# Expert products in f16 high and low parts, with weights split ahead of time

## The edit

During the first cross attention, SyncE loads the weights of all eight experts in 24 pieces, POOL writes each as a high f16 part (a copy) and a low f16 part (the f32 value minus the high part), and SyncE stores both to a new tensor in HBM. In the expert stage the tiles' weights come from there, in the same number of bytes. Each f32 product becomes three f16 products (high x high, high x low, low x high): for the rows of a tile and its hidden rows ScalarE takes the high part out of PSUM and VectorE the low part. The hidden rows are padded with zeros to 768 columns. The rows are gathered four tiles ahead in place of three, and on TensorE and ScalarE the turning of the rows after next comes ahead of the second half of up and of the gate. Left out of the diff below: the gathers' and turns' indices (3 and `s % 3` become 4 and `s % 4`), and the declarations of the new HBM tensor and its semaphores.

```diff
@@ -725,10 +725,13 @@
         stream_dma(sp, n, context_pieces(n, layer)[2:])
         if layer == 0:
             load_moe(sp, n)
+            load_experts(sp, n)

     @block.gpsimd
     def _(pool):
         stream_split(pool, n, context_pieces(n, layer)[2:])
+        if layer == 0:
+            cut_experts(pool, n)

     @block.tensor
     def _(pe):
@@ -1138,6 +1141,44 @@
     sp.dma_start(n.lower[:], n.ins["lower"]).then_inc(n.w_router, 16)
     sp.dma_start(n.plan[:], n.ins["plan"]).then_inc(n.w_router, 16)
     sp.dma_start(n.before[:], n.ins["before"]).then_inc(n.w_router, 16)
+
+
+MOE_PARTS = ((0, UP // 2), (UP // 2, UP // 2), (UP, DOWN))
+
+
+def moe_chunk(n, i):
+
+    e, part = divmod(i, 3)
+    first, width = MOE_PARTS[part]
+    raw = n.arena_a[0][:, :].bitcast(F32)[:, i % 2 * DOWN:i % 2 * DOWN + width]
+    cut = n.arena_a[1][:, i % 2 * 2 * DOWN:i % 2 * 2 * DOWN + 2 * width]
+    return (n.ins["moe"][e, :, first:first + width], raw, cut, n.moe16[e, :, 2 * first:2 * first + 2 * width], width)
+
+
+def load_experts(sp, n):
+
+    for i in range(3 * NE + 2):
+        if i >= 2:
+            _, _, cut, rows, _ = moe_chunk(n, i - 2)
+            sp.wait_ge(n.moe_cut, i - 1)
+            sp.dma_start(rows, cut).then_inc(n.moe_stored[i % 2], 16)
+        if i < 3 * NE:
+            source, raw, _, _, _ = moe_chunk(n, i)
+            sp.dma_start(raw, source).then_inc(n.moe_landed[i % 2], 16)
+
+
+def cut_experts(pool, n):
+
+    for i in range(3 * NE):
+        _, raw, cut, _, width = moe_chunk(n, i)
+        pool.wait_ge(n.moe_landed[i % 2], 16 * (i // 2 + 1))
+        if i >= 2:
+            pool.wait_ge(n.moe_stored[i % 2], 16 * (i // 2))
+        pool.drain()
+        n.nc.gpsimd.tensor_copy(cut[:, 0:width], raw)
+        pool.drain()
+        n.nc.gpsimd.tensor_tensor(cut[:, width:2 * width], raw, cut[:, 0:width], ALU.subtract) \
+            .then_inc(n.moe_cut, 1)


 def linear_pieces(n):
@@ -1185,21 +1226,21 @@
     target = sb("target", [SLOTS, TILES], I32)
     share = sb("share", [TOK, 2, NB])
     extra = [sb(f"extra{j}", [P, UP + DOWN]) for j in range(2)]
-    w = [a[:, 0:2 * (UP + DOWN)].bitcast(F32) for a in n.arena_a] + [z[:] for z in extra]
-    w_up = [z[:, 0:UP].rearrange("p (k m) -> p k m", k=KD) for z in w]
-    w_down = [z[:, UP:].rearrange("p (c d) -> p c d", d=D) for z in w]
-    xg = sb("xg", [SLOTS, 3, D])
-    xgT = sb("xgT", [P, 2, KD, SLOTS])
+    w = [a[:, 0:2 * (UP + DOWN)] for a in n.arena_a] + [z[:, :].bitcast(F16) for z in extra]
+    w_up = [z[:, 0:2 * UP].rearrange("p (k z m) -> p k z m", k=KD, z=2) for z in w]
+    w_down = [z[:, 2 * UP:].rearrange("p (z c d) -> p z c d", z=2, d=D) for z in w]
+    xg = sb("xg", [SLOTS, 4, D])
+    xgT = [sb(f"xgT{j}", [P, 2, KD, SLOTS], F16) for j in range(2)]
     th = sb("th", [SLOTS, HID])
     u = sb("u", [SLOTS, HID])
-    hid = sb("hid", [SLOTS, 2, HID])
-    hidT = sb("hidT", [P, 6, SLOTS])
+    hid = sb("hid", [SLOTS, 2, 6 * P])
+    hidT = [sb(f"hidT{j}", [P, 6, SLOTS], F16) for j in range(2)]
     out = sb("out", [SLOTS, 2, D])
     pair = extra[0][0:TOK, 0:2 * NB * D].rearrange("p (r b d) -> p r b d", r=2, b=NB)
     y = extra[1][0:TOK, 0:NB * D].rearrange("p (b d) -> p b d", b=NB)
     router = [sb(f"router{j}", [P, KD, NE], F16) for j in range(2)]
     S = lambda s: sem["m_" + s]
-    gathered = [S(f"gathered{j}") for j in range(3)]
+    gathered = [S(f"gathered{j}") for j in range(4)]
     stored = [S(f"stored{j}") for j in range(2)]
     up_in = [S(f"up_in{j}") for j in range(4)]
     down_in = [S(f"down_in{j}") for j in range(4)]
@@ -1225,15 +1266,17 @@
         stream_dma(sp, n, linear_pieces(n)[0:2])
         sp.dma_start(n.bias[2][:], n.ins["b_out"]).then_inc(n.w_linear, 16)
         sp.wait_ge(S("routed"), 4)
+        for j in range(2):
+            sp.wait_ge(n.moe_stored[j], 16 * (3 * NE // 2))
         for s in range(TILES):
             e = sp.value_load(expert[0:1, s:s + 1], min_val=0, max_val=NE - 1)
-            source_of = n.ins["moe"][bass.ds(e, 1), :, :].rearrange("o p c -> (o p) c")
+            source_of = n.moe16[bass.ds(e, 1), :, :].rearrange("o p c -> (o p) c")
             if s >= 4:
                 sp.wait_ge(S("up_ps"), s - 3)
-            sp.dma_start(w[s % 4][:, 0:UP], source_of[:, 0:UP]).then_inc(up_in[s % 4], 16)
+            sp.dma_start(w[s % 4][:, 0:2 * UP], source_of[:, 0:2 * UP]).then_inc(up_in[s % 4], 16)
             if s >= 4:
                 sp.wait_ge(S("down_ps"), s - 3)
-            sp.dma_start(w[s % 4][:, UP:], source_of[:, UP:]).then_inc(down_in[s % 4], 16)
+            sp.dma_start(w[s % 4][:, 2 * UP:], source_of[:, 2 * UP:]).then_inc(down_in[s % 4], 16)
             if s in (10, 14):
                 stream_dma(sp, n, linear_pieces(n)[2 + (s - 10) // 4:3 + (s - 10) // 4])
         for j in range(2):
...
@@ -1286,8 +1330,8 @@
             act.wait_ge(S("xT_ps"), s + 1)
             if s >= 2:
                 act.wait_ge(S("up_ps"), s - 1)
-            nc.scalar.copy(xgT[:, s % 2, :, :], bank[:, 6, 0:KD * SLOTS].rearrange("p (k t) -> p k t", k=KD)) \
-                .then_inc(S("xgT"), 1)
+            nc.scalar.copy(xgT[0][:, s % 2, :, :], bank[:, 6, 0:KD * SLOTS].rearrange("p (k t) -> p k t", k=KD)) \
+                .then_inc(S("xgT_hi"), 1)

         def gate(s):
             act.wait_ge(S("up_ps"), s + 1)
@@ -1299,8 +1343,9 @@
             act.wait_ge(S("hidT_ps"), s + 1)
             if s:
                 act.wait_ge(S("down_ps"), s)
-            nc.scalar.copy(hidT[:, 3:6, :], bank[:, 3 * (s % 2) + 1, 0:3 * SLOTS]
-                           .rearrange("p (c t) -> p c t", c=3)).then_inc(S("hidT_act"), 1)
+            for g in range(2):
+                nc.scalar.copy(hidT[0][:, 3 * g:3 * g + 3, :], bank[:, 3 * (s % 2) + g, 0:3 * SLOTS]
+                               .rearrange("p (c t) -> p c t", c=3)).then_inc(S("hidT_hi"), 1)

         def copy_out(s):
             act.wait_ge(S("down_ps"), s + 1)
@@ -1313,10 +1358,10 @@
         gate(0)
         for s in range(TILES):
             turn_back(s)
+            if s + 2 < TILES:
+                copy_rows(s + 2)
             if s + 1 < TILES:
                 gate(s + 1)
-            if s + 2 < TILES:
-                copy_rows(s + 2)
             copy_out(s)
         layernorm_scalar(act, n, y, n.x, LN_EXPERTS)
         high_part_scalar(act, n, 1)
@@ -1432,16 +1477,26 @@
             dve.drain()
             if s >= 2:
                 dve.wait_ge(S("hidT_ps"), s - 1)
-            nc.vector.tensor_tensor(hid[:, s % 2, :], u[:], span(s)[:, HID:2 * HID], ALU.mult) \
+            nc.vector.tensor_tensor(hid[:, s % 2, 0:HID], u[:], span(s)[:, HID:2 * HID], ALU.mult) \
                 .then_inc(S("hid"), 1)

+        def low_rows(s):
+            dve.wait_ge(S("xgT_hi"), s + 1)
+            nc.vector.tensor_tensor(xgT[1][:, s % 2, :, :], bank[:, 6, 0:KD * SLOTS]
+                                    .rearrange("p (k t) -> p k t", k=KD), xgT[0][:, s % 2, :, :], ALU.subtract) \
+                .then_inc(S("xgT"), 1)
+
+        low_rows(0)
+        low_rows(1)
         make_hidden(0)
         for s in range(TILES):
-            dve.wait_ge(S("hidT_ps"), s + 1)
-            if s:
-                dve.wait_ge(S("down_ps"), s)
-            nc.vector.tensor_copy(hidT[:, 0:3, :], bank[:, 3 * (s % 2), 0:3 * SLOTS]
-                                  .rearrange("p (c t) -> p c t", c=3)).then_inc(S("hidT"), 1)
+            for g in range(2):
+                dve.wait_ge(S("hidT_hi"), 2 * s + g + 1)
+                nc.vector.tensor_tensor(hidT[1][:, 3 * g:3 * g + 3, :], bank[:, 3 * (s % 2) + g, 0:3 * SLOTS]
+                                        .rearrange("p (c t) -> p c t", c=3), hidT[0][:, 3 * g:3 * g + 3, :],
+                                        ALU.subtract).then_inc(S("hidT"), 1)
+            if s + 2 < TILES:
+                low_rows(s + 2)
             if s + 1 < TILES:
                 make_hidden(s + 1)

...
@@ -1500,31 +1555,31 @@
             if k == 0:
                 pe.wait_ge(up_in[s % 4], 16 * (s // 4 + 1))
                 pe.wait_ge(S("xgT"), s + 1)
-            for j in range(3):
-                cols = slice(512 * j, min(512 * (j + 1), 2 * HID))
-                ins = nc.tensor.matmul(span(s)[:, cols], xgT[:, s % 2, k, :], w_up[s % 4][:, k, cols],
-                                       start=k == 0, stop=k == KD - 1)
+            for i, (a, z) in enumerate(((0, 0), (0, 1), (1, 0))):
+                for j in range(3):
+                    cols = slice(512 * j, min(512 * (j + 1), 2 * HID))
+                    ins = nc.tensor.matmul(span(s)[:, cols], xgT[a][:, s % 2, k, :], w_up[s % 4][:, k, z, cols],
+                                           start=k == 0 and i == 0, stop=k == KD - 1 and i == 2)
             if k == KD - 1:
                 ins.then_inc(S("up_ps"), 1)

         def turn_hidden(s):
             pe.wait_ge(S("hid"), s + 1)
             for c in range(6):
-                m = min(P, HID - c * P)
```

(44 more changed lines are left out.)

## The computation

```python
scores = softmax(xf @ gate_w.T)                  # xf: the tokens, width 256
expert_weights, expert_indices = top_k(scores, 2)
expert_weights = expert_weights / sum(expert_weights)
x_rep = repeat(xf, 2)
for e in range(8):
    m = (flat_idx == e)[:, None]
    xe = where(m, x_rep, 0.0)
    h = silu(xe @ w1[e].T) * (xe @ w3[e].T)      # hidden width 704
    out = h @ w2[e].T
    y = y + where(m, out, 0.0)
y = sum(y * expert_weights)
```

## Baseline

| what | value |
|---|---|
| time, median of 3 runs | 1135.87 us (1130.86 to 1138.76) |
| profiled execution, its own time | 1141.63 us |
| its span in the profile | 1139.7 us |
| busy share of the span: TensorE, VectorE, ScalarE, POOL | 82%, 52%, 47%, 18% |
| first cross attention, 300 to 400 us: TensorE, VectorE, ScalarE, POOL busy | 100.00, 53.53, 61.60, 0.00 us |
| expert stage, 620 to 700 us: TensorE, VectorE, ScalarE, POOL busy | 76.14, 19.21, 15.58, 23.65 us |
| TensorE's wait for gathered rows, 520 to 715 us | 13.7 us in 3 waits, the longest 5.1 |

### One profiled run, no edit

One profiled execution on the slowest core, in us unless ns is written; L12 is line 12 of the kernel. 1 busy time (PEld: TensorE's weight loads), 2 busy tenths in 40 slices (PEclk: granted clock), 3 DMA queues, 4 the chain that ended last, 5 costly groups with the idle time before them and its releaser, 6 DMA issues. The chain is left out here.

```text
span 1139.7 us, 20354 instructions
## 1 busy us (share of the span) xinstructions
PE 931.0 (82%) x7387; PEld 654.4 (57%) x7387; DVE 597.1 (52%) x1451; ACT 537.4 (47%) x1247; POOL 203.5 (18%) x166
## 2 busy tenths in 40 slices
PE   2439958999999999837998989469998899997454
PEld 1235645667666766624555555258997566665234
DVE  5675375555555555451221222378775555555876
ACT  3735435665666566411211212134443566665576
POOL 2224446000000000001333233144000320000140
PEclk9768979999999999957998999779998899999677
DMA  4211214000000000058766863321000410000001
GB/s 159 74 37 37 75 43 126 1 1 1 0 0 0 0 0 0 1 197 337 291 218 258 318 263 129 79 79 59 0 0 1 157 40 1 1 1 1 0 1 33
DMA packets 19000, 86.07 MB, mean 76 GB/s; under 512 B 3200, under 2 KB 7504, under 8 KB 14224
## 3 DMA queue, kind: packets, MB, share of 16 engines
q1 hardware_dynamic: 16928, 79.83, 19.8%
q0 software_dynamic: 2016, 5.51, 1.5%
HBM read 80.74 MB, written 4.59 MB: 75 GB/s over the span
## 5 line engine op out<-in xcount | busy, mean ns | idle before, releaser
L940 ACT ACTIVATE c_prob<-c_prob,c_negmax 112x375 f32<-112x375 f32 x192 | 115.1, 601 | 58.1 <-DVE c_negmax L1047 39.2
L1047 DVE CUSTOM_DVE_ANT_0 c_prob<-bank,c_maskbias 112x375 f32<-112x375 f32 x128 | 65.3, 544 | 44.6 <-issue 44.6
L782 PE MATMUL bank<-ident,c_prob 112*125 112x112 f32 x576 | 84.9, 283 | 0.0
L796 PE MATMUL bank<-c_pT,c_v 125*64 125x112 f32 x1152 | 76.3, 267 | 0.5 <-issue 0.4
L782 PEld LDWEIGHTS bank<-ident,c_prob 112*125 112x125 f32 x576 | 70.2, 188 | 9.7 <-issue 0.3
L796 PEld LDWEIGHTS bank<-c_pT,c_v 125*64 125x64 f32 x1152 | 55.9, 136 | 32.3 <-issue 26.8
L771 PE MATMUL bank<-c_kT,c_qT 64*112 64x375 f16 x576 | 65.9, 334 | 1.6 <-DVE c_qT L1035 1.3
L970 ACT COPY c_pT<-bank 125x336 f32<-125x336 f32 x96 | 41.9, 437 | 52.1 <-PE bank L782 51.5
L929 ACT CAST c_kT<-bank 128x375 f16<-128x375 f32 x96 | 45.4, 473 | 43.4 <-PE bank L744 43.4
L164 PE MATMUL bank<-xT,arena_b 128*128 (+1 forms) x1152 | 63.3, 215 | 2.6 <-PEq L2112 2.1
L164 PEld LDWEIGHTS bank<-xT,arena_b 128*128 128x128 f16 x1152 | 59.8, 99 | 6.0 <-issue 2.4
(11 more groups left out here) (288 smaller groups left out, 1968.1 us busy)
## 6 DMA issues: line engine op xcount, KB each, us to landing
arena_a<-in_moe SPq DMA_DIRECT2D x11, 1408.0 KB, 8.8
m_extra<-in_moe SPq DMA_DIRECT2D x10, 1408.0 KB, 8.7
staging<-in_ctxT SPq DMA_DIRECT2D x16, 562.5 KB, 3.6
arena_a<-in_moe SPq DMA_DIRECT2D x11, 768.0 KB, 4.6
m_extra<-in_moe SPq DMA_DIRECT2D x10, 768.0 KB, 4.4
staging<-in_w_ffn SPq DMA_DIRECT2D x3, 1024.0 KB, 4.8
staging<-in_wkv SPq DMA_DIRECT2D x3, 1024.0 KB, 4.8
staging<-in_w_qkv SPq DMA_DIRECT2D x3, 1024.0 KB, 8.9
```

The costliest lines, as they stand in the source:

```text
L782: ins = nc.tensor.transpose(bank[0:CT, 4 + g, t * TOK:(t + 1) * TOK], prob[:, 2 * (s % 2) + g, t * CT:(t + 1) * CT], n.ident[0:TOK, 0:TOK])
L796: ins = nc.tensor.matmul(bank[g * DH:(g + 1) * DH, 6 + parity, s * TOK:(s + 1) * TOK], v[:, parity, t, (2 * s + g) * DH:(2 * s + g + 1) * DH],
L940: nc.scalar.activation(prob[:, slot, :], prob[:, slot, :], ACT.Exp, scale=-1.0, bias=negmax[:, slot:slot + 1], accum_out=total[:, parity, ...
L1047: nc.vector.tensor_tensor_reduce(out=prob[:, slot, :], in0=bank[0:TOK, 2 + g, 0:CTX], in1=maskbias[:], scale=-1.0, scalar=3e38, op0=ALU.ad ...
```

## Timing with the edit

The kernel now needs 3.2% less time.

The changed kernel takes 1102.66 us (median of four runs, 1098.51 to 1104.37) against 1137.32 us before (four runs): a ratio of 0.9677, with a 95% interval of 0.9622 to 0.9733. It is faster by about 3%. The ratio is not the quotient of the two medians, which is 0.970.

What follows compares the result with a forecast made beforehand. TensorE was taken to set the pace of the expert stage's 21 tiles, with transfers nearly binding after the change. From 1135.9 us, 31 us for shorter tiles came off and 2 us for POOL's split went on: 1107 us, range 1090 to 1130.

Steps and rivals of the forecast that it cites:

- the shorter tiles: Expert stage tile loop: 7.1 us a tile in place of 8.58, 21 x 1.5 = 31 us gained.
- The up product: Expert tiles on TensorE: three f16 products per half take 1.88 us, 0.6 us less, 1.2 us a tile.
- The down product: Expert tiles on TensorE: 2.9 us becomes 2.05 in 18 passes, or no gain if weight loads aren't hidden; 0 to 0.8 us.
- The floor of the transfers: Expert tiles: bytes stay, so the floor stays 0.76 x 8.58 = 6.5 us a tile and transfers become nearly binding.
- POOL's split in the cross attention: First cross attention: splitting adds about 101 us of POOL, idle there for some 300 us, and costs 2 us.
- The strongest way to the other side: Cross attention: POOL slows VectorE, TensorE starves for half of 101 us, about 1155 us; chance of slower 0.08.

## Afterwards

### Why the prediction was right

The forecast was 1107 us (1090 to 1130), and 1102.7 us was measured. The direction and the place were right. That the amount came so close is luck: the shorter tiles were undersized by 14.8 us (31 forecast, 45.8 read from the trace), and what the loop loses outside its steady tiles, 9.8 us more than before, was not in the sum.

**The main cause.** Three f16 passes in place of an f32 product shorten a tile on TensorE from 8.58 to 6.40 us, 45.8 us over 21 tiles, and gathers asked for one tile earlier keep the waits for rows from growing more. Each part alone is worth about 22 us: with the deeper gathers and f32 products the kernel took 1115.2 us, with the f16 products, the new order on TensorE and the old depth 1115.8 us, against 1137.3 us.

Of the 45.8 us the loop shows 36.0. TensorE's waits for rows grew from 13.7 to 20.9 us all the same. The rest was lost mainly at the loop's two ends: TensorE waits there 3.1 us for VectorE instead of 1.2, and the last down product takes 3.79 us, at a granted clock of 0.54, instead of some 2 (behind the engines' busy times stand the clock, the DMA share and GB/s):

```profile
685.60:689.30 3.70, 3.70 (x18) 2.42 (x18) 0.30 (x1) 0.00 (x0) 0.00 (x0) 0.54 0.02 4
```

With the gathers six tiles ahead, and the row buffers moved to make room for them, the kernel took 1080.3 us and TensorE waited for no rows in the loop, so that late rows cost the changed kernel some 20 to 22 us (20.3 in the loop, 22.4 in the time).

**The up product: right.** 0.6 us less was forecast for each half of the product of the rows with w1 and w3. The halves went from 2.36 and 2.47 us, measured between starts, to 1.78. The Trainium skill, "FP8 and Floating Point Precision", section "TensorE Precision Notes", counts four passes for a true f32 product. An estimate from that is 0.75 of the time for three f16 ones, and the trace agrees, with 0.72 to 0.75.

**The down product: too careful.** It was said to gain 0 to 0.8 us, since the weight loads between short passes might not be hidden. Of the 1.5 us forecast for a tile, 1.2 were the up product, so that 0.3 was left for this. It went from 2.88 to 1.96 us, a gain of 0.92: the loads were hidden, as 18 passes of 256 columns follow each other at 109 ns while a weight load takes 98 ns. In f32 a load took 190 ns:

```profile
L1581 PEld LDWEIGHTS bank<-arena_a,m_hidT 128*128 128x128 f16 x72 | 7.0, 98 | 1.5
```

```profile
L1526 PEld LDWEIGHTS bank<-arena_a,m_hidT 128*128 128x128 f32 x40 | 7.3, 190 | 0.8
```

The Trainium skill, "TensorE: Matmul & The Clock Gate", section "Weight-path perf modes — Fast Weight Load (FWL) and DoubleRow", says that the fast weight load is on for 128 weights of a type other than f32. The two durations agree in direction.

**The floor of the transfers: wrong.** "Their floor, 0.76 x 8.58 = 6.5 us" was to make them nearly binding, and 7.1 us a tile was taken, well inside TensorE's forecast 6.6 to 7.4. The loop ran at 6.40 us, below the floor, with no wait for weights. The share of 0.76 is also the mean of a stretch with a wait in it; the 0.81 of an undisturbed stretch would have made some 7 us. The bytes of a tile are the same (297 GB/s x 8.58 us = 2.55 MB before, 397 x 6.40 = 2.54 MB after). At a share of 0.81 the transfers moved 297 GB/s, which in proportion would be 367 at a full share; they moved 397. So the busy share under part load was no measure of what the engines can move here. The best 5.5 us of the expert stage before moved 430 GB/s, from which an estimate is 5.9 us a tile. How far below 6.40 us they could go was not tried.

**The gathers: left out.** The sum had no term for them, though the profile before showed three waits, 13.7 us, in the loop. That the kernel with f32 products gained 22 us from one buffer more means that such a wait cost more than its length: TensorE ran at a slower clock after it, 0.62 of full speed in the 4.5 us after the first (columns as above):

```profile
572.50:577.00 4.50, 4.50 (x13) 3.45 (x14) 0.00 (x0) 0.37 (x1) 0.00 (x0) 0.62 0.12 33
```

On the other side, POOL also drains and splits a piece of the next stage's weights four times in the loop, and the gather behind the first comes 14.9 us after the end of the scatter ahead of it. Tiles that pass faster leave less time for that. Had the forecast counted 45.8 us from the tiles and nothing for these, it would have been 1135.9 - 45.8 + 2 = 1092 us.

**POOL's split in the cross attention: right.** 101 us of POOL and a cost of 2 us were forecast; it took 104.1 us, and the first routing product of TensorE after it came at 500.28 instead of 500.01 us. The strongest way to the other side, TensorE starved through a slower VectorE, did not happen: the operation of VectorE that feeds the softmax kept its 544 ns, and TensorE stayed full.

### What to carry to other kernels

When one engine is made faster, list what is fed to it by another engine's queue in program order, and count in tiles how far ahead each feed is issued: a lead that is enough at 8.6 us a tile is short at 6.4. Here rows that came late behind the next stage's work cost 20 to 22 us, nearly half of what the shorter products had freed, and one more row buffer alone was worth as much as all of the f16 work alone. Ahead of work that POOL starts with a drain, look for a scatter: the drain here lasted until the scatter had landed. Take a transfer floor from bytes and from the best rate that the trace shows, not from a busy share at part load.

### What the hardware showed that was not expected

One kind of VectorE operation was held up by POOL's split. The first row is of 200 to 320 us before, the second of the same stretch after:

```profile
L1070 DVE TENSOR_TENSOR c_oT<-c_normal,c_oT 128x448 f16<-128x448 f32 x6 | 3.7, 614 | 0.0
```

```profile
L1073 DVE TENSOR_TENSOR c_oT<-c_normal,c_oT 128x448 f16<-128x448 f32 x6 | 10.5, 1745 | 0.0
```

It is the subtraction with both inputs in SBUF, and its mean went from 614 to 1745 ns. The single operations show why. Two of these operations, each with the subtraction of POOL that was under way (start us, length us):

```profile
249.84 2.86 POOL L1180 TENSOR_TENSOR arena_a<-arena_a 128x1408 f16<-128x1408 f32 x1
```

```profile
250.71 2.48 DVE L1073 TENSOR_TENSOR c_oT<-c_normal,c_oT 128x448 f16<-128x448 f32 x1
```

```profile
228.16 2.86 POOL L1180 TENSOR_TENSOR arena_a<-arena_a 128x1408 f16<-128x1408 f32 x1
```

```profile
230.63 0.88 DVE L1073 TENSOR_TENSOR c_oT<-c_normal,c_oT 128x448 f16<-128x448 f32 x1
```

All six that met a subtraction of POOL ended 0.48 to 0.49 us after that subtraction did, whatever they had started with (0.85 to 2.61 us in length), while POOL's took the same 2.86 or 3.11 us, by their size, whether they met one or not. VectorE's next one, after POOL's last, took 0.61 us. So VectorE's operation waited for POOL's to end. The transfers, which are new in this stretch too, were not the cause: at a DMA share of 0.35 one took 1.77 us, at 0.82 one took 2.48. The operations that read one input from PSUM kept their times (544 ns for the shifted scores, 545 for the low part of the keys). The Trainium skill, "GPSIMD Engine Reference", section "Specifications", says that POOL's SBUF interfaces are shared with VectorE, with contention for VectorE's instructions with two SBUF inputs; the trace agrees. The six cost some 7 us of VectorE in all (10.5 - 3.7), which was half idle there. A stage bound by VectorE with such operations would have paid for the split.
